# Macaron block: one PSUM bank per tile for its whole chain, masked queries of tiles 1 to 3 on GpSimd, another order of the engine programs

**Profile.** One profiled execution on the slowest core, in us unless ns is written; L12 is line 12 of the kernel. 1 busy time (PEld: TensorE's weight loads), 2 busy tenths in 40 slices (PEclk: granted clock), 3 DMA queues, 4 the chain that ended last, 5 costly groups with the idle time before them and its releaser, 6 DMA issues.

```text
span 68.0 us, 1878 instructions; the slowest of 8 cores (66.0 to 68.0 us)
## 1 busy us (share of the span) xinstructions
PE 58.2 (85%) x729; PEld 43.5 (64%) x729; DVE 49.0 (72%) x132; ACT 46.7 (69%) x136; POOL 17.9 (26%) x38
## 2 busy tenths in 40 slices
PE   0869979798999999999999999999975999999400
PEld 0316537274876787886789788899743999866100
DVE  1219514489899998999999997999496356784540
ACT  0702999969489999966720991499347498998850
POOL 5601602631698440000340005002046105002000
PEclk9999999999999999999999999999999559999995
DMA  0784089100000000000000000000100000000111
GB/s 0 148 220 155 2 275 338 78 0 0 10 10 0 0 10 0 0 10 0 0 0 0 10 0 0 0 0 10 39 0 0 0 0 0 0 10 0 39 39 39
DMA packets 1720, 2.45 MB, mean 36 GB/s; under 512 B 176, under 2 KB 1200, under 8 KB 1712
## 3 DMA queue, kind: packets, MB, share of 16 engines
q1 hardware_dynamic: 1424, 1.70, 8.0%
q10 hardware_dynamic: 288, 0.63, 3.7%
HBM read 2.07 MB, written 0.26 MB: 34 GB/s over the span
## 4 chain that ended last, share of the span: by engine, by line
PE 56%; ACT 16%; DVE 14%; DMA 6%; issue 3%; POOL 1%; DVEq 0%
PE ps L1015 12%; PE ps L1056 6%; PE ps L981 6%; DMA xt<-x 6%; PE ps L992 6%; PE ps L928 5%; ACT mag L336 4%; PE ps L1061 4%; PE ps L1067 4%; PE ps L883 3%; DVE prob_T L717 3%; ACT ln_var L336 3%; DVE nmax L707 2%; PE ps L960 2%; PE ps L1025 2%
## 5 line engine op out<-in xcount | busy, mean ns | idle before, releaser
L336 ACT ACTIVATE prob<-ps 128x480 f32<-128x480 f32 (+1 forms) x20 | 10.5, 578 | 5.8 <-PE ps L992 5.8
L707 DVE TENSOR_REDUCE nmax<-ps 128x3 fp32r<-128x480 f32 (+1 forms) x20 | 12.0, 654 | 0.8 <-PE ps L981 0.6
L717 DVE STREAM_TRANSPOSE prob_T<-prob 128x480 f32<-128x480 f32 (+1 forms) x20 | 12.3, 657 | 0.2
L1015 PE MATMUL ps<-prob_T,v_heads 128*36 128x96 f32 (+3 forms) x256 | 9.7, 227 | 0.1
L1015 PEld LDWEIGHTS ps<-prob_T,v_heads 128*36 128x36 f32 x256 | 8.8, 113 | 1.2 <-issue 0.5
L878 PE MATMUL ps<-ident_b 128*128 128x512 bf16 x17 | 6.7, 513 | 1.9 <-POOL ident_b L244 1.9
L992 PE MATMUL ps<-nmax,ident_r 128*128 128x480 f32 (+1 forms) x20 | 7.4, 432 | 0.1
L336 ACT ACTIVATE ln_var<-mv,const_col 128x1 f32<-128x1 f32 (+1 forms) x17 | 4.6, 289 | 2.4 <-DVE mv L632 2.3
L981 PE MATMUL ps<-rope,q_heads 32*128 32x160 f32 (+4 forms) x128 | 5.6, 304 | 0.0
L981 PEld LDWEIGHTS ps<-rope,q_heads 32*128 32x128 f32 x128 | 4.4, 185 | 0.9 <-ACT q_heads L336 0.3
L1056 PE MATMUL ps<-n2T,late_sb 128*128 128x128 f32 x24 | 4.6, 342 | 0.3 <-ACT n2T L336 0.3
(11 more groups left out here) (100 smaller groups left out, 115.5 us busy)
## 6 DMA issues: line engine op xcount, KB each, us to landing
late_sb<-late SPq DMA_DIRECT2D x1, 640.0 KB, 5.9
cos_sin<-tables SPq DMA_DIRECT2D x1, 512.0 KB, 4.7
qkv_sb<-qkv ACTq DMA_DIRECT2D x1, 358.0 KB, 5.3
raw<-angles ACTq DMA_DIRECT2D x1, 256.0 KB, 4.3
out<-x SPq DMA_DIRECT2D x4, 64.0 KB, 1.5
xt<-x SPq DMA_DIRECT2D x2, 64.0 KB, 4.3
xt<-x SPq DMA_DIRECT2D x1, 128.0 KB, 5.2
```

What stands on the lines that cost most here:

```text
L336: return nc.scalar.activation(*a, **k)
L707: v.tensor_reduce(nmax[:, g, i, 0:n], SCORE_BANK[i][:, 0:n * cs].rearrange("p (j c) -> p j c", c=cs), AX, ALU.max, negate=True).then_inc(m ...
L717: v.transpose(dst, src).then_inc(turned, 1)
L1015: ins = mm(dst, v_heads[:, j, 2 * a + b, :], turned_blocks(2 * a + b, col, high - low), start=(j == first), stop=True, skip_group_check=True)
```

**Starting point.**

- median of 3 runs: 69.38 us (68.79 to 69.4)
- profiled execution, its own time: 69.92 us
- its span on the slowest core (core 6): 68.0 us (cores: 66.0 to 68.0)
- busy: PE, PEld: 58.2 us (85%), 43.5 us (64%)
- busy: DVE, ACT, POOL: 49.0 us (72%), 46.7 us (69%), 17.9 us (26%)
- DMA: 2.45 MB in, 1.5 us for a store to land

**Reference program.**

```python
def spectral(x):                        # x: one sequence, 512 x 128
    real = x @ cos(theta + theta_noise)
    imag = x @ sin(phi + phi_noise)
    return sqrt(real * real + imag * imag)

x = x + 0.5 * spectral(layernorm(x))
y = layernorm(x)
# 16 heads of 8, rotary positions, key j seen by query i if j <= i and i - j <= 128
h = y + attention(layernorm(y) * g1 + b1, wq, wk, wv) @ wo
n = layernorm(h) * g2 + b2
x = x + h + (silu(n @ w1) * (n @ w3)) @ w2      # hidden 352, padded to 384
out = x + 0.5 * spectral(layernorm(x))
```

**Modification.**

- Each tile has one bank (`CHAIN_BANK`) for every matrix product of its chain but the gate product, which has `GATE_BANK`; the waits that hand the banks over follow.
- The masked queries of units 1 and 2, eight ScalarE products by a column of `qmask`, become one GpSimd product for each unit (128x512 and 128x1024 elements). Unit 0's stay.
- `qkv` is issued on the queue of x once the first tile of x has landed, and no longer at the start on ScalarE's.
- The lists of all engines are in another order. Tile 0's `project_down`, `turned_x2` and `spectral_2`, its sigmoid, `clamp_up`, `weight_up`, `sum_x2` and `x3_` now stand behind the last group of attention; `weighedT` and `attn_T` of tile 1 and `project_out` of tile 1 stand earlier. At the start ScalarE copies the three units of x^T ahead of the squares. `NORM1_POOL = 2` leaves the same two units' norm on VectorE.

```diff
-        ATTN_BANK = (X, X, S0, S2)
-        WO_BANK = (Y, Y, S1, S3)
-        N2_BANK = (X, X, S0, S2)
-        UP_BANK = (Y, Y, S1, S3)
-        GATE_BANK = (X, X, S0, S2)
-        DOWN_BANK = (Y, Y, S1, S3)
-        X2T_BANK = (X, X, S0, S2)
-        SPEC2_BANK = (Y, Y, S1, S3)
+        CHAIN_BANK = (Y, TURN_BANK, S0, S2)
+        GATE_BANK = (X, X, S1, S3)
...
+            sp.wait_ge(x_in[0], 16)
+            sp.dma_start(qkv_sb[:], qkv).then_inc(qkv_in, 16)
...
+            def heads(k):
+
+                pool.wait_ge(roped_pool[0], k)
+                lo, hi = UNITS[k]
+                shape = [P, TJ * (hi - lo), 4, BQ]
+                src = rope[:, 0, cols(k)].rearrange("p (j n) -> p j n", n=BQ)
+                g.tensor_tensor(q_heads[:, TJ * lo:TJ * hi], src.unsqueeze(2).to_broadcast(shape),
+                                qmask.unsqueeze(1).unsqueeze(3).to_broadcast(shape), ALU.mult).then_inc(heads_pool, 1)
...
             residual_input(2)
             rope_both()
+            heads(1)
             residual_input(3)
             rope_one(0)
+            heads(2)
             rope_one(1)
             residual_sum(0)
             norm2(0)
-            gate(0)
-            power_2(0)
             residual_sum(1)
             norm2(1)
             residual_sum(2)
+            gate(0)
             residual_sum(3)
             gate(1)
+            power_2(0)
             power_2(1)
...
             act.dma_start(raw[:], angles).then_inc(angles_in, 16)
-            act.dma_start(qkv_sb[:], qkv).then_inc(qkv_in, 16)
...
             exp(0, 0)
-            spread_values(0, 0)
             exp(0, 1)
-            normedT(2)
             exp(0, 2)
             exp(0, 3)
-            split_heads(1, 0)
-            split_heads(1, 1)
-            split_heads(1, 2)
-            split_heads(1, 3)
+            normedT(2)
+            spread_values(0, 0)
             spread_values(0, 1)
             spread_values(0, 2)
             spread_values(0, 3)
-            split_heads(2, 0)
-            split_heads(2, 1)
-            split_heads(2, 2)
-            split_heads(2, 3)
-            o_copy(0)
             exp(1, 0)
             exp(1, 1)
...
-            attn_T(0)
+            o_copy(0)
             exp(2, 0)
             exp(2, 1)
             exp(2, 2)
             exp(2, 3)
+            o_copy(1)
+            exp(3, 0)
+            attn_T(0)
+            exp(3, 1)
+            exp(3, 2)
+            exp(3, 3)
+            attn_T(1)
             h_ln(0)
             h_exp(0)
+            o_copy(2)
             normed2T(0)
-            exp(3, 0)
-            exp(3, 1)
-            sigmoid_exp(0)
-            exp(3, 2)
-            exp(3, 3)
-            o_copy(1)
-            sigmoid_ln(0)
-            sigmoid_out(0)
             exp(4, 0)
             exp(4, 1)
-            turned_x2(0)
             exp(4, 2)
-            o_copy(2)
-            square_2(0)
             exp(4, 3)
-            x2_ln(0)
-            mag2_ln(0)
-            x2_exp(0)
-            mag2_exp(0)
-            attn_T(1)
-            o_copy(3)
-            attn_T(2)
             h_ln(1)
             h_exp(1)
...
             turn(2, 0)
-            residual(0)
-            h_stats_(0)
             turn(2, 1)
             turn(2, 2)
             turn(2, 3)
+            normalise(0)
             maximum(3, 0)
             maximum(3, 1)
             maximum(3, 2)
             maximum(3, 3)
-            clamp_up(0)
+            normalise(1)
+            residual(0)
             turn(3, 0)
+            h_stats_(0)
             turn(3, 1)
             turn(3, 2)
             turn(3, 3)
-            weight_up(0)
             maximum(4, 0)
             maximum(4, 1)
             maximum(4, 2)
-            sum_x2(0)
             maximum(4, 3)
             turn(4, 0)
             turn(4, 1)
             turn(4, 2)
-            x2_stats_(0)
-            normalise(1)
             turn(4, 3)
-            x3_(0)
-            normalise(2)
             residual(1)
             h_stats_(1)
+            normalise(2)
+            clamp_up(0)
+            weight_up(0)
             normalise(3)
             residual(2)
             h_stats_(2)
+            clamp_up(1)
             norm2(2)
             residual(3)
             h_stats_(3)
-            clamp_up(1)
+            weight_up(1)
+            sum_x2(0)
...
                     pe.wait_ge(heads_act, 3)
                 if g == 1:
-                    pe.wait_ge(heads_act, 7)
+                    pe.wait_ge(heads_pool, 1)
                 if g == 2:
                     pe.wait_ge(roped_pool[1], 1)
-                    pe.wait_ge(heads_act, 11)
+                    pe.wait_ge(heads_pool, 2)
...
             def weighedT(t):
                 pe.wait_ge(o_out, t + 1)
-                if t > 0:
-                    pe.wait_ge(attn_done, t)
+                if t == 0:
+                    pe.wait_ge(vbd_ready, 8)
+                    pe.wait_ge(rot_out[0], 2)
+                    pe.wait_ge(rot_out[1], 2)
+                if t == 1:
+                    pe.wait_ge(rot_out[1], 3)
+                if t == 2:
+                    pe.wait_ge(exp_done, QUADS * (NG - 1) + 1)
+                if t == 3:
+                    pe.wait_ge(exp_done, QUADS * (NG - 1) + 3)
...
+            def hidden_gate(t):
                 if t == 1:
-                    pe.wait_ge(xT_out[1], 1)
+                    pe.wait_ge(weighted_ready, 1)
                 if t == 2:
                     pe.wait_ge(exp_done, QUADS * (NG - 1) + 2)
                 if t == 3:
                     pe.wait_ge(exp_done, QUADS * NG)
...
+            weighedT(0)
             score(3)
-            normed2T(0)
-            weigh(4)
-            hidden(0)
+            weigh(5)
             shift(3, 0)
+            attn_T(0)
             shift(3, 1)
+            weighedT(1)
             shift(3, 2)
+            project_out(0)
             shift(3, 3)
             mask(4, 0)
-            weigh(5)
+            attn_T(1)
             mask(4, 1)
             mask(4, 2)
-            hidden_gate(0)
             mask(4, 3)
             score(4)
             weigh(6)
-            project_down(0)
+            weigh(7)
+            normed2T(0)
             shift(4, 0)
             shift(4, 1)
             shift(4, 2)
-            turned_x2(0)
-            weigh(7)
-            spectral_2(0)
+            hidden(0)
+            weighedT(2)
             shift(4, 3)
-            weighedT(1)
+            project_out(1)
+            hidden_gate(0)
             weigh(8)
-            attn_T(1)
-            weighedT(2)
             weigh(9)
-            project_out(1)
             attn_T(2)
             weighedT(3)
+            normed2T(1)
             project_out(2)
             attn_T(3)
-            normed2T(1)
+            hidden(1)
             project_out(3)
-            hidden(1)
+            hidden_gate(1)
             normed2T(2)
-            hidden_gate(1)
+            project_down(0)
             hidden(2)
             normed2T(3)
             hidden_gate(2)
             hidden(3)
             project_down(1)
             hidden_gate(3)
+            turned_x2(0)
+            project_down(2)
+            spectral_2(0)
             turned_x2(1)
```

More of the change, by code:

```diff
@@ L52 @@
 POOL_NORMS, POOL_GATES, POOL_POWERS = 2, 2, 2
+NORM1_POOL = 2
 PACK = 5 * P + 12 + 2 * BQ
@@ L179, in build @@
         proj_mm, rot_out, roped_dve, roped_pool = (qk(n) for n in ("proj_mm", "rot_out", "roped_dve", "roped_pool"))
-        heads_dve, heads_act, v_mm, vbd_ready = (
-            sem(n) for n in ("heads_dve", "heads_act", "v_mm", "vbd_ready"))
+        heads_dve, heads_act, heads_pool, v_mm, v_out, vbd_ready = (
+            sem(n) for n in ("heads_dve", "heads_act", "heads_pool", "v_mm", "v_out", "vbd_ready"))
         scores, max_done, shifted, exp_done, turned, pv_done, o_out, oT_mm, den_done, attn_done = (
@@ L431, in attn_T @@
                 act.wait_ge(attnT_mm, t + 1)
-                activation(attnT[:, tile_cols(t)], ATTN_BANK[t][:, 0:P], ACT.Copy).then_inc(attnT_out, 1)
+                activation(attnT[:, tile_cols(t)], CHAIN_BANK[t][:, 0:P], ACT.Copy).then_inc(attnT_out, 1)
             def h_ln(t):
@@ L457, in turned_x2 @@
                 act.wait_ge(xT_mm[1], t + 1)
-                activation(xT[:, 1, tile_cols(t)], X2T_BANK[t][:, 0:P], ACT.Copy).then_inc(xT_out[1], 1)
+                activation(xT[:, 1, tile_cols(t)], CHAIN_BANK[t][:, 0:P], ACT.Copy).then_inc(xT_out[1], 1)
             def x2_ln(t):
@@ L467, in square_2 @@
                 act.wait_ge(spec_mm[1], t + 1)
-                activation(sq[:, 1, t], SPEC2_BANK[t][:, 0:2 * P], ACT.Square).then_inc(sq_out[1], 1)
+                activation(sq[:, 1, t], CHAIN_BANK[t][:, 0:2 * P], ACT.Square).then_inc(sq_out[1], 1)
             def mag2_ln(t):
@@ L484, in _ @@
             turned_x(0)
+            turned_x(1)
+            sines()
             centred_x()
-            sines()
-            turned_x(1)
```

(185 more changed lines are left out.)

10 lines of the change are left out of this document (5 added, 5 removed).

**Effect.** The edit cost 0.63% of the run time.

The changed kernel took 69.86 us (median of 12 runs, 69.48 to 70.18), the kernel before 69.34 us beside it: a ratio of 1.0063, 95% interval 1.0039 to 1.0086. It is 0.5 us slower where 1.9 us less was forecast.

A forecast was written before the change was run, and what follows sets the result against it. TensorE and VectorE were taken to bound attention, with nothing full behind the last group until ScalarE sets the changed tail. 1.3 + 0.5 + 1.0 - 0.9 = 1.9 us off 69.4 gave 67.5 us, range 65.9 to 69.4.

The forecast's parts named there:

- Attention shorter by 1.3 us, since tile 0's down and spectral products leave it: Attention: tile 0's 0.90 and 0.63 us products leave, one output projection comes in; about 1.3 us of TensorE gained.
- 0.5 us from x landing earlier: Start: the first x takes 4.02 us to land beside angles and qkv; with qkv behind it, 0.5 us less.
- 1.0 us from the filled hole at 48 us and the clock: Tail: tile 0's products fill TensorE's 1.3 us hole and the clock may not fall; 1.0 us gained.
- 0.9 us lost since ScalarE gets a fourth tile in the tail: Tail: ScalarE, with sixteen to seventeen of some eighteen us full, now sets the tail; 0.9 us lost.
- the two tail terms: Tail: 1.0 us gained for TensorE's hole and the clock, and 0.9 us lost to ScalarE's fourth tile.
- GpSimd's products making the scores wait: Ahead of groups 1 and 2: 1.3 and 2.7 us products delay TensorE; with ScalarE's longer tail 70.5 us; slower, chance 0.12.

**Why the prediction was wrong.**

The forecast was 67.5 us, 1.9 us faster; the change made the kernel 0.5 us slower, 69.86 us, which is outside the range of 65.9 to 69.4 us.

The main cause is a part of the change that the forecast left out: the new order of the first steps on ScalarE and TensorE. ScalarE now copies the third unit of x^T and takes two logarithms between its table load and the square of tile 0, which puts the square 1.95 us behind the start of the load where it was 1.29 on every core. TensorE, which has nothing to do before the centred weights come back, stands idle for 1.75 us where it was 1.00 (two cores at full clock); the first scores there start at 16.06 us where they started at 15.20. With these lists alone put back, the cores at full clock ended at 66.2 us of span where the changed kernel had 67.4. The other way round, the new start lists alone made the kernel before 2.0% slower (70.68 us).

A second cause is why the time, which goes by the slowest core, gained only 0.3 us when those lists were put back. The new order of attention's first group puts the projections of tile 1 behind the first shift, and TensorE then waits 0.57 us ahead of that shift. Behind this wait some cores fall to the half clock at 18 us. With the start lists put back alone this still happened to 17 of 72 cores, and the kernel took 69.58 us, no faster than before. With the old start lists and two warm-up products in that wait no core of 32 fell and the kernel took 68.42 us, 0.9848 of before beside it.

Point by point:

- **Attention shorter by 1.3 us, since tile 0's down and spectral products leave it.** This step failed: the work left, but most of the time did not. On two full-clock cores, from the first scores to the end of the last `weigh`, TensorE's busy time fell from 32.16 to 31.06 us, close to the forecast, but the stretch only from 32.40 to 32.13. Its idle time in it grew from 0.24 to 1.07 us: 0.57 us ahead of the first shift, for VectorE's first maximum, and some 0.5 us in small pieces in the groups behind it. The forecast took the work that leaves a full engine as time; a list can be full because it has filler at each wait, and the wait under the filler was not priced. That the time went into these waits is read from the traces. Only the part in the first group was tried: with the norm and the projections of tile 1 put back ahead of the first shift there, and the rotation between the maxima, full-clock cores ended at 66.8 us against 66.2 without this.
- **0.5 us from x landing earlier.** Over-sized. The load of the slowest core was taken for all; on most cores ScalarE's first copy of x^T starts at 4.48 us with either kernel, behind TensorE's five warm-up products. The new loads alone gave 0.24 us.
- **1.0 us from the filled hole at 48 us and the clock.** The place was right: TensorE is busy 3.84 us instead of 3.08 of those 4.4, and the half clock of the tail is gone. But a half clock now comes at about 18 us, on 15 of 96 cores, where before it came in the tail on 52 of 144 cores. It costs a core more there: from the first scores to the last output sum a core at full clock took 48.8 us before and one with the half clock in the tail 49.7; changed, it is 48.4 and 49.7.
- **0.9 us lost since ScalarE gets a fourth tile in the tail.** This loss did not come. ScalarE has 14.8 us of work in the 18 us behind 48 us, not sixteen to seventeen. From the last `weigh` to the last output sum a full-clock core took 16.43 us before and 16.31 after, and the core that the forecast was worked out on, with its half clock there, 17.29 against 16.31. So the two tail terms together, 0.1 us gained in the forecast, agree with the full-clock cores by luck: on the core that they were made for the tail gave 1.0 us, which the half clock at 18 us then took.
- **GpSimd's products making the scores wait** was the way to a slower kernel, at 70.5 us. It is not what happened: they take 1.04 and 1.89 us, and with the queries back on ScalarE the kernel took 69.95 us, no less.

On the two compared full-clock cores the parts are 0.9 us lost at the start, 0.3 gained in attention, 0.1 gained in the tail, and 0.3 lost behind the last output sum, where two stores now leave together: 0.8 us slower.

Of the clock itself, the rows show 1.00, and 0.50 in a window that lies wholly in the slow stretch (a core with the old start lists put back, 18 to 20 us, behind waits of 0.55 and 0.57 us). The Trainium skill, TensorE: Matmul & The Clock Gate, "Part 1: The HAM clock gate", names the same two states, half and full, set by how busy the engine has lately been. The trace agrees with both states.

**What to carry to other kernels.**

When new lists for all engines come in one change, compare the first 15 us step by step as well as the stage that the change is named for: here a new order of the first steps, with a copy and two logarithms ahead of one square, cost the full-clock cores 1.2 us, more than all the rest of the change gave them. Before counting work removed from a full engine as gain, ask for each wait that the work covered who ends it; if another engine ends it, the gain may be only a hole, and here a hole of 0.57 us was followed by the half clock on some cores. With eight cores and the slowest one counting, look at every core's span and clock, and price two things apart: what a core at full clock takes, and how many cores meet the half clock and where.

**What was not expected of the hardware.**

- Two warm-up products (0.59 us in a 0.57 us wait, on top of the old start lists) took the share of cores with a half clock in mid-kernel from 17 of 72 to none of 32, and the time from 69.6 to 68.4 us, though they compute nothing that is used. The two kernels were run in different sets, beside which the kernel before took 69.3 and 69.6 us.
- The half clock costs more at 18 us than in the tail: from the first scores to the last output sum, cores with it at 18 us took 1.3 us more than the full-clock cores of the same kernel (49.7 against 48.4, changed), cores with it in the tail 0.9 us more (49.7 against 48.8, before).
- An idle stretch alone does not decide it. The new start lists alone left TensorE idle for 1.75 us ahead of its spectral products (read on one core), and none of the eight profiled cores fell at 18 us; with the old order of attention's first group on top of the old start lists there was an idle 0.74 us at 18.2 us, and 3 of 80 cores had a half clock. Which stretch counts, and why some cores fall and others with the same waits do not, is left open.
- GpSimd's product over 128x1024 elements with both inputs broadcast took 1.89 us, where one over 128x384 with two full inputs took 1.0 us, so 1.8 against 2.6 ns for each element of a row.
